# Layer-1 edges of a graph network: edge directions loaded and normalised once, cross product moved from GpSimd to VectorE

**Profiler page.** How to read it: one execution, slowest core, us unless ns; L and a number is a source line. 1 busy time by engine, 2 the same in 40 slices (tenths; PEclk the granted TensorE clock), 3 DMA queues, 4 the chain that set the end, 5 groups by cost and what they waited for, 6 DMA issues and landing times. The chain is left out here.

```text
span 5423.3 us, 117757 instructions
## 1 busy us (share of the span) xinstructions
PE 4064.8 (75%) x29310; PEld 3600.6 (66%) x29310; DVE 4347.9 (80%) x13650; ACT 2817.3 (52%) x8333; POOL 3229.1 (60%) x2946
## 2 busy tenths in 40 slices
PE   5676888888888888868878875666888477775767
PEld 4665777676777776756668764666787466665656
DVE  6887999999999999977777757999443387776998
ACT  5675555555555555539965535666322133334665
POOL 1112888888788888850048766666465477773322
PEclk8776888888888888979988875666677588887998
DMA  7997111111111111106643436777343223324555
GB/s 203 197 198 164 34 35 35 35 34 35 34 35 34 35 35 35 22 22 213 223 110 60 60 44 215 245 246 245 82 56 55 35 42 42 41 38 157 190 196 173
DMA packets 673464, 540.96 MB, mean 100 GB/s; under 512 B 357300, under 2 KB 527612, under 8 KB 672942
## 3 DMA queue, kind: packets, MB, share of 16 engines
q1 hardware_dynamic: 587166, 463.39, 30.5%
q0 software_dynamic: 86032, 73.97, 9.2%
HBM read 291.83 MB, written 245.21 MB: 99 GB/s over the span
## 5 line engine op out<-in xcount | busy, mean ns | idle before, releaser
L308 ACT ACTIVATE d_H<-d_X,d_shift,d_rstd 128x96 f32<-128x96 f32 (+2 forms) x2352 | 905.5, 464 | 535.2 <-DVE d_shift L303 533.5
L489 PE MATMUL d_psV<-K,d_H 128*96 128x128 f32 (+1 forms) x1568 | 310.9, 332 | 579.1 <-ACT d_H L308 576.9
L698 POOL DMA_INDIRECT e_X<-x,e_index x392 | 437.2, 1115 | 497.0 <-DMA e_index<-idx 357.6
L1677 ACT COPY e_OT<-e_psZ 128x512 f32<-128x512 f32 (+1 forms) x980 | 535.6, 583 | 245.1 <-PE e_psZ L1789 236.5
L1897 DVE TENSOR_TENSOR e_prod<-e_T,e_ak 128x2048 f32<-128x2048 f32 x294 | 654.4, 2281 | 4.7 <-issue 4.5
L1920 DVE TENSOR_REDUCE e_R<-e_prod 128x32 f32<-128x2048 f32 x294 | 653.2, 2278 | 0.0
L489 PEld LDWEIGHTS d_psV<-K,d_H 128*96 128x96 f32 (+1 forms) x1568 | 188.2, 148 | 662.8 <-ACT d_H L308 517.7
L1655 POOL TENSOR_TENSOR e_outer_v<-e_ak 128x1024 f32<-128x1024 f32 x294 | 608.0, 2470 | 0.7 <-PE e_psZ L1789 0.7
L1632 POOL TENSOR_TENSOR e_outer_p<-e_XA 128x1024 f32<-128x1024 f32 x294 | 570.6, 1969 | 7.5 <-PE e_psZ L1789 5.6
L249 DVE BATCH_NORM_STATS2 d_bn<-d_X 128x6 f32<-128x160 f32 (+1 forms) x1568 | 415.2, 313 | 137.2 <-DMA d_X<-x 69.4
L520 PE MATMUL d_psO<-W,d_HvT 96*128 96x96 f32 (+1 forms) x2352 | 461.0, 334 | 0.0
(11 more groups left out here) (232 smaller groups left out, 11756.1 us busy)
## 6 DMA issues: line engine op xcount, KB each, us to landing
d_X<-x SPq DMA_DIRECT2D x388, 320.0 KB, 3.1
x<-d_Y SPq DMA_DIRECT2D x194, 320.0 KB, 8.1
p<-d_Y SPq DMA_DIRECT2D x97, 384.0 KB
d_Pt<-p SPq DMA_DIRECT2D x97, 384.0 KB, 3.5
t<-e_zero SPq DMA_DIRECT2D x97, 320.0 KB
d_T<-t SPq DMA_DIRECT2D x97, 320.0 KB, 3.1
out<-d_Y SPq DMA_DIRECT2D x97, 320.0 KB
e_EQ<-same SPq DMA_DIRECT2D x388, 64.0 KB, 1.8
```

What stands on the lines that cost most here:

```text
L308: return nc.scalar.activation(out_ap, in_ap, ACT.Relu, bias=self.shift[0:n, b, q:q + 1], scale=self.rstd[0:n, b, q:q + 1])
L489: nc.tensor.transpose(psV[0:96, b % 2, q * n:(q + 1) * n], H[0:n, b, q // 2, at:at + 96], ident[0:n, 0:n])
L698: return pool.indirect_dma_start(out=out_ap, out_offset=None, in_=tab, in_offset=bass.IndirectOffsetOnAxis(ap=index, axis=0))
L1677: nc.scalar.copy(OT[:, t.slot % 2, h, :, 0:n], psZ[:, (h + 1) % 2, :].rearrange("p (c q) -> p c q", c=4)[:, :, 0:n]).then_inc(q["half_out" ...
```

**Old kernel.**

| what | value |
|---|---|
| median of three runs | 5416.88 us |
| profiled execution, own time | 5425.09 us |
| its span in the trace | 5423.3 us |
| busy over the span: TensorE, VectorE, ScalarE, GpSimd | 75%, 80%, 52%, 60% |
| window 2900 to 3000 us (layer-1 edges): TensorE, VectorE, ScalarE, GpSimd busy | 84.71, 77.25, 51.65, 80.13 us of 100 |
| granted TensorE clock in that window | 0.81 |
| DMA share in that window | 0.40 |

**Reference program.**

```python
rhat = edge_attr / jnp.linalg.norm(edge_attr, axis=-1, keepdims=True)     # edge_attr: 12500 x 3
sh1 = SQRT3 * rhat
w = jax.nn.relu(edge_feature @ W_fc1) @ W_fc2
w0, w1, w2, w3, w4 = jnp.split(w, [64, 128, 160, 192], axis=-1)
xs, xv = s[dst], v[dst]                                                    # 64 scalars, 32 vectors of 3
out0a = w0 * xs
out0b = w3 * (jnp.einsum('emi,ei->em', xv, sh1) * INV_SQRT3)
out1a = (w1 * xs)[:, :, None] * sh1[:, None, :]
out1b = w2[:, :, None] * xv
out1c = w4[:, :, None] * (jnp.cross(xv, sh1[:, None, :]) * INV_SQRT2)
tp = jnp.concatenate([out0a, out0b, out1a.reshape(E, -1), out1b.reshape(E, -1), out1c.reshape(E, -1)], axis=-1)
agg = jax.ops.segment_sum(tp, src, num_segments=N) / DENOM
```

**Modification.** The three direction components of all edges are loaded into one buffer, EV (128 partitions x 98 tiles x 3), by one transfer of the full tiles and one of the last, put at the head of SyncE's program of the layer-0 edges. At the start of the layer-1 edges VectorE squares, sums, inverts and scales all of them in seven instructions, with one square root on ScalarE; the steps read rhat and sh by tile, at an address that depends on the loop's register. The six small instructions of VectorE, ScalarE's root and the EA load of each step go. The cross product's three instructions move from GpSimd to VectorE; GpSimd keeps the gather and the add.

```diff
+        EV = outer.enter_context(nc.sbuf_tensor("EV", [P, tiles, 3], F32))
...
 # layer-1 edges, SyncE
-                        e.loads(sp, tile, rows_used(e), (q["sh"],), q["z_turned"])
+                        e.loads(sp, tile, rows_used(e), None, q["z_turned"])
 # GpSimd
-                            nc.gpsimd.tensor_tensor(ca[0:n], v[:, 1:4, :], repeat(sh[0:n, b, 2:5], 2, V), ALU.mult)
-                            nc.gpsimd.tensor_tensor(cb[0:n], v[:, 2:5, :], repeat(sh[0:n, b, 1:4], 2, V), ALU.mult)\
-                                .then_inc(q["pool_products"], 1)
-                            pool.wait_ge(q["pool_products"], t.n + 1)
-                            nc.gpsimd.tensor_tensor(CR[0:n, b], ca[0:n], cb[0:n], ALU.subtract).then_inc(q["cross"], 1)
...
 # VectorE, ahead of its steps
+                    nc.vector.tensor_tensor(SQ[:, :, :], EV[:, :, :], EV[:, :, :], ALU.mult).then_inc(q["squared"], 1)
...
+                    nc.vector.tensor_scalar(sh[:, :, 0:3], rhat[:, :, :], 3.0 ** 0.5, None, ALU.mult)
+                    nc.vector.tensor_scalar(sh[:, :, 3:5], rhat[:, :, 0:2], 3.0 ** 0.5, None, ALU.mult).then_inc(q["sh"], 1)
+                    dve.wait_ge(q["sh"], 1)
+
+                    def at(per_tile, t):
+                        return per_tile[0:t.rows, bass.ds(t.n, 1), :].rearrange("p a c -> p (a c)")
...
 # VectorE, in a step
-                            nc.vector.tensor_tensor(dp[0:n], XV[0:n, b, 0:3, :], repeat(rhat[0:n, b, :], 2, V), ALU.mult)\
-                                .then_inc(q["dot_products"], 1)
-                            nc.vector.reciprocal(rn[0:n, b:b + 1], root[0:n, b:b + 1]).then_inc(q["rn"], 1)
...
-                            nc.vector.tensor_tensor(sq[0:n], e.EA[0:n, b, 0:3], e.EA[0:n, b, 0:3], ALU.mult).then_inc(q["squared"], 1)
...
-                            nc.vector.tensor_scalar(rhat[0:n, b, :], a, rn[0:n, b:b + 1], None, ALU.mult).then_inc(q["rhat"], 1)
-                            nc.vector.tensor_scalar(sh[0:n, b, 0:3], a, rn[0:n, b:b + 1], 3.0 ** 0.5, ALU.mult, ALU.mult)
-                            nc.vector.tensor_scalar(sh[0:n, b, 3:5], a[:, 0:2], rn[0:n, b:b + 1], 3.0 ** 0.5, ALU.mult, ALU.mult)\
-                                .then_inc(q["sh"], 1)
...
-                            nc.vector.tensor_reduce(n2[0:n, b:b + 1], sq[0:n], AX_X, ALU.add).then_inc(q["n2"], 1)
+                            v, s5 = XV[0:n, b, :, :], at(sh, t)
+                            nc.vector.tensor_tensor(dp[0:n], v[:, 0:3, :], repeat(at(rhat, t), 2, V), ALU.mult).then_inc(q["dot_products"], 1)
+                            nc.vector.tensor_tensor(ca[0:n], v[:, 1:4, :], repeat(s5[:, 2:5], 2, V), ALU.mult)
+                            nc.vector.tensor_tensor(cb[0:n], v[:, 2:5, :], repeat(s5[:, 1:4], 2, V), ALU.mult).then_inc(q["products"], 1)
+                            dve.wait_ge(q["dot_products"], t.n + 1)
...
                             nc.vector.tensor_reduce(DT[0:n, b], dp[0:n].rearrange("p i u -> p u i"), AX_X, ALU.add).then_inc(q["dot"], 1)
+                            dve.wait_ge(q["products"], t.n + 1)
+                            nc.vector.tensor_tensor(CR[0:n, b], ca[0:n], cb[0:n], ALU.subtract).then_inc(q["cross"], 1)
...
 # layer-0 edges, SyncE, ahead of its steps
+                    sp.wait_ge(ev_set, 1)
+                    sp.dma_start(EV[:, 0:full_tiles, :], ea[0:full_tiles * P, EA3:EA64].rearrange("(t p) c -> p t c", p=P)).then_inc(ev_in, 16)
+                    if tiles > full_tiles:
+                        sp.dma_start(EV[0:last_edges, full_tiles, :], ea[full_tiles * P:E, EA3:EA64]).then_inc(ev_in, 16)
                     sweep(sp, tiles, full_tiles, last_edges, LAST, step)
+                    sp.wait_ge(ev_in, 16 * (1 if tiles == full_tiles else 2))
 # layer-0 edges, GpSimd
+                    nc.gpsimd.memset(EV[:, :, :], 1.0).then_inc(ev_set, 1)
```

More of the change, by code:

```diff
@@ L734, in loads @@
                     sp.dma_start(self.index[0:n, b, :], idx2[bass.ds(t.n * P, n), :]).then_inc(self.index_in[b], 16)
-                t = tile(self.ea_lag)
+                t = tile(self.ea_lag) if ea_used is not None else None
                 if t:
@@ L806, in layer1_edges @@
                 XS, XV = sb("XS", [P, NB, S]), sb("XV", [P, NB, 5, V])
-                n2, root, rn = sb("n2", [P, NB]), sb("root", [P, NB]), sb("rn", [P, NB])
-                rhat, sh = sb("rhat", [P, NB, 3]), sb("sh", [P, NB, 5])
-                sq, w1x, Wt = sb("sq", [P, 3]), sb("w1x", [P, S]), sb("Wt", [P, NB, 224])
+                SQ, N2 = sb("SQ", [P, tiles, 3]), sb("N2", [P, tiles])
+                rhat, sh = sb("rhat", [P, tiles, 3]), sb("sh", [P, tiles, 5])
+                w1x, Wt = sb("w1x", [P, S]), sb("Wt", [P, NB, 224])
                 ca, cb, dp = sb("ca", [P, 3, V]), sb("cb", [P, 3, V]), sb("dp", [P, 3, V])
@@ L815, in layer1_edges @@
                     "turned", "xt_out", "vt_out", "mixed", "hid_out", "xv_out", "filter", "filter_out",
-                    "squared", "n2", "root", "rn", "rhat", "sh", "pool_products", "cross", "dot_products", "dot", "w1x", "z_ready",
+                    "squared", "n2", "root", "rn", "rhat", "sh", "products", "cross", "dot_products", "dot", "w1x", "z_ready",
                     "z_turned", "z_out", "linear", "result")}
@@ L863, in _ @@
                 def _(act):
+                    act.wait_ge(q["n2"], 1)
+                    nc.scalar.activation(N2[:, :], N2[:, :], ACT.Sqrt).then_inc(q["root"], 1)
                     def step(tile):
@@ L899, in step @@
                             nc.scalar.copy(XV[0:n, b, 3:5, :], v[:, 0:2, :]).then_inc(q["xv_out"], 1)
[L900 to L904, removed]
                         t = tile(MAP)
@@ L985, in _ @@
                     nc.vector.tensor_copy(FC2[0:64, :], w("fc2")).then_inc(padded, 1)
+                    nc.vector.tensor_tensor(SQ[:, :, :], EV[:, :, :], EV[:, :, :], ALU.mult).then_inc(q["squared"], 1)
+                    dve.wait_ge(q["squared"], 1)
+                    nc.vector.tensor_reduce(N2[:, :], SQ[:, :, :], AX_X, ALU.add).then_inc(q["n2"], 1)
+                    dve.wait_ge(q["root"], 1)
+                    nc.vector.reciprocal(N2[:, :], N2[:, :]).then_inc(q["rn"], 1)
+                    dve.wait_ge(q["rn"], 1)
+                    nc.vector.tensor_tensor(rhat[:, :, :], EV[:, :, :], repeat(N2[:, :], 2, 3), ALU.mult).then_inc(q["rhat"], 1)
+                    dve.wait_ge(q["rhat"], 1)
+                    nc.vector.tensor_scalar(sh[:, :, 0:3], rhat[:, :, :], 3.0 ** 0.5, None, ALU.mult)
[3 more added lines that the diff above has]
+                        return per_tile[0:t.rows, bass.ds(t.n, 1), :].rearrange("p a c -> p (a c)")
                     def step(tile):
@@ L1003, in step @@
                             dve.wait_ge(q["w1x"], t.n + 1)
-                            dve.wait_ge(q["sh"], t.n + 1)
-                            nc.vector.tensor_tensor(zv[:, :, 0:S], repeat(w1x[0:n], 1, 3), repeat(sh[0:n, b, 0:3], 2, S), ALU.mult)
+                            nc.vector.tensor_tensor(zv[:, :, 0:S], repeat(w1x[0:n], 1, 3), repeat(at(sh, t)[:, 0:3], 2, S), ALU.mult)
                             dve.wait_ge(q["cross"], t.n + 1)
@@ L1029, in step @@
-                        if tr:
-                            n, b = tr.rows, tr.slot
-                            dve.wait_ge(q["root"], tr.n + 1)
-                            nc.vector.reciprocal(rn[0:n, b:b + 1], root[0:n, b:b + 1]).then_inc(q["rn"], 1)
[L1033 to L1040, removed]
-                            nc.vector.tensor_tensor(sq[0:n], e.EA[0:n, b, 0:3], e.EA[0:n, b, 0:3], ALU.mult).then_inc(q["squared"], 1)
@@ L1042, in step @@
[L1042 to L1046, removed]
-                            nc.vector.tensor_reduce(DT[0:n, b], dp[0:n].rearrange("p i u -> p u i"), AX_X, ALU.add).then_inc(q["dot"], 1)
[L1048 to L1056, removed]
-                            nc.vector.tensor_scalar(rhat[0:n, b, :], a, rn[0:n, b:b + 1], None, ALU.mult).then_inc(q["rhat"], 1)
-                            nc.vector.tensor_scalar(sh[0:n, b, 0:3], a, rn[0:n, b:b + 1], 3.0 ** 0.5, ALU.mult, ALU.mult)
-                            nc.vector.tensor_scalar(sh[0:n, b, 3:5], a[:, 0:2], rn[0:n, b:b + 1], 3.0 ** 0.5, ALU.mult, ALU.mult)\
-                                .then_inc(q["sh"], 1)
@@ L1061, in step @@
-                        if ts:
-                            n, b = ts.rows, ts.slot
-                            dve.wait_ge(q["squared"], ts.n + 1)
-                            nc.vector.tensor_reduce(n2[0:n, b:b + 1], sq[0:n], AX_X, ALU.add).then_inc(q["n2"], 1)
+                        t = tile(FILTER)
+                        if t:
+                            n, b = t.rows, t.slot
+                            dve.wait_ge(q["xv_out"], t.n + 1)
+                            if positive(t.n):
+                                dve.wait_ge(q["dot"], t.n)
+                            if positive(t.n):
```

(9 more changed lines are left out.)

**Forecast.** The prediction took VectorE to bound the layer-1 step at about 3.7 us after the change, TensorE close behind. 5417 us less 88 for the steps plus 20 for the load gave about 5350 us, range 5315 to 5400.

**Effect.** New time over old: 0.9979, so close to no change.

The changed kernel takes 5409.03 us (median of 20 runs, 5400.72 to 5416.27) against 5421.35 us for the kernel before (20 runs beside them): a ratio of 0.9979, 95% interval 0.9972 to 0.9986.

What follows compares the result with a forecast made beforehand.

Steps and rivals of the forecast that it cites:

- GpSimd's three pieces of work: Layer-1 edges: two indirect transfers and the cross product, done in turn on GpSimd, set the step of 4.62 us.
- VectorE's wait for the cross product: Layer-1 edges: VectorE stands 83.5 us over 98 tiles, 0.85 us a tile, for GpSimd's cross product; this would go.
- The step that failed: Layer-1 edges: the step would fall from 4.62 to about 3.7 us, set by VectorE.
- TensorE close behind: Layer-1 edges: TensorE, 84.71 of 100 us busy at a clock of 0.81, would be nearly as limiting as VectorE.
- 88 us: Layer-1 edges: the gain forecast from a step shorter by 0.9 us, over 98 tiles.
- VectorE's bargain: Layer-1 step: three products cost about 0.5 us; small scalings save 0.38, reciprocal, square and sum perhaps 0.2 us.
- gapless but for the one wait: Layer-1 edges: VectorE works through its list without a gap except 0.85 us a tile for the cross product.
- The load of all directions: Head of layer 0, ahead of its first tile's indices: some 12,500 pieces of 12 bytes, put at 20 us.
- 12 us for the pieces themselves: Load at the head of layer 0: 12,500 pieces at about 15 ns each over 16 engines; issuing might take longer.
- The feared case: Head of layer 0: the load runs as 98 small ones of 1.6 us, 157 us in all, ending at 5486 us.

**Why the prediction missed the size.**

**The main cause.** In the layer-1 edges each tile's result rows are added into a table by an indirect DMA that has to wait until the last tile's add has landed. That takes 1.56 us of issue and 2.86 us of landing, 4.4 us a tile. Before the change GpSimd needed 4.6 to 4.7 us a tile for gather, add and cross product, so the floor lay 0.2 to 0.3 us below and showed only where the phase drained. The change took the cross product out and the phase fell onto the floor: 4.47 us a tile. With the adds of odd tiles sent into a second table, so that two adds are under way at once, the changed kernel fell to 5286.51 us and 3.13 us a tile, without the price of adding the second table into the first; the same edit to the kernel before brought 21 us, and in its trace nearly all that the phase gained (27.6 of 31.0 us) lies in the drain.

**What sets the step, right half.** The prediction said that GpSimd's three pieces of work set the step and that VectorE's wait for the cross product would go. Both hold: the wait went from 83.5 us to 0.0, and with the cross product alone put back on GpSimd the time was 5422.27 us, level with the kernel before. The direction of the forecast rests on this.

**The step that failed.** The prediction let the tile fall from 4.62 to about 3.7 us, set by VectorE with TensorE close behind, and took 88 us for it. It asked what GpSimd would do less of, and left out what GpSimd would wait for next. The kernel's own program says that an add waits for the one before it to land, and the last six distances between adds in the trace of before, 4.43 us each with GpSimd doing nothing else, gave the size. The sum from those would have been (4.68 - 4.43) x 97 = 24 us for the adds. The trace shows 20.1 us there, at 4.47 us a tile, and another 4.4 us in the filling of the pipeline, which no sum had; that the phase as a whole became 24.4 us shorter is near the sum by luck. The freed time became a new wait: VectorE stands 87.1 us for gathered rows, because the gather comes behind the waiting add in GpSimd's order.

**VectorE's bargain.** The prediction took it that three wide products cost VectorE about what the six small instructions saved. That was close, and the addresses from a register showed no cost: the products still start 0.16 to 0.17 us apart. The 3.7 us that it gave VectorE for a tile were too many: with the chain of adds split, two dot products stood 3.16 to 3.18 us apart. One term was missing. In the kernel before VectorE's products beside GpSimd's cross product ran longer: from the start of the first instruction of Z to the end of its 192-wide product it took 1.15 us on average, and 0.80 us in the changed kernel, 0.35 us a tile less. And VectorE's list was not gapless but for the one wait: four smaller waits in the trace of before add up to 31 us, 0.3 us a tile. TensorE, which the prediction put close behind, did a tile in 3.2 us too, at a higher clock (last section). So with the chain split the change is worth 111 us, more than the 88 us of the prediction: that taking the cross product off GpSimd frees the step was right, behind a limit that it didn't look for.

**The load of all directions.** It was put at 20 us and costs 9.7 us: the first gather of layer 0 comes 12.42 us after the first memset instead of 2.69 us. With the load moved behind layer 0's steps the kernel took 5399.04 us, 10 us less, and the first gather came after 2.70 us. Most of the 9.7 us is SyncE's issue of the two transfers, 7.0 us, which the prediction allowed for beside 12 us for the pieces themselves. The feared case, one small load after the other for 157 us, didn't come: the 12,416 pieces of the full tiles went in as one transfer.

**The sum.** 24.4 us gained in the phase less 9.7 us at the start of layer 0 is 14.7 us in these two phases of the trace; the medians differ by 12 us.

The Trainium skill, page "DMA: Bandwidth & Descriptors", section "Anatomy of one DMA — SWDGE (gpsimd) path", says that most of the fixed cost of a transfer issued by GpSimd is waiting for the write's receipt at the target memory, and gives that cost as about 2.0 us. The trace agrees that the landing and not the issue is the larger part; its number here is larger, 2.86 us from the end of the issue to the next one, and that is the one to use. The same page, under "Rules for kernel authors", says to wait for the earlier DMA's semaphore when an accumulating DMA touches the same bytes. That is why the chain was broken by a second table and not by dropping the wait; no run here shows what would be lost.

**What to carry to other kernels.**

When an engine's list sets the step, work out before the change what that engine would wait for if it had less to do, above all on transfers that wait for their predecessor to land. Where a pipeline drains, the trace often shows such a floor by itself: here seven adds in a row with nothing else, 4.43 us apart. In such a step, work moved off the engine is worth little more than the distance to that floor; with the chain split first, the same move here is worth 111 us instead of 12, before the price of adding the two tables up. And a load that is needed two phases later belongs behind the first loads of the phase that it is put in, not ahead of them.

**What was not expected of the hardware.**

TensorE's granted clock was 0.81 to 0.91 in the two 100 us windows from 2900 to 3100 us of the kernels before and after. There TensorE stood for VectorE's Z in more than half of the steps, 35.5 us (before) and 34.2 us (after) between 2850 and 3050 us. With the chain of adds split these waits came to 3.8 us, TensorE was busy for 97.31 of 100 us, and it was granted 1.00, its upper level of 2.4 GHz, in every window of 50 us from 2850 to 3050 us. So the busy share of TensorE before the change (84.71 of 100 us at 0.81) overstated how near it was to its limit: with the chain split it did a tile in 3.2 us.

GpSimd's cross product took longer beside an add than alone. In the kernel before, while the pipeline filled and there were no adds yet, the first of its three instructions was recorded with 0.36 us; once it started while an add was still being issued, with 1.06 us:

```profile
2782.36 0.36 POOL L854 TENSOR_TENSOR e_ca<-e_XV,e_sh 128x96 f32<-128x96 f32 x1
...
2952.34 1.61 POOL L702 DMA_INDIRECT p<-e_R,e_uniq  x1 [0.30 <-DVE e_sh L1059]
...
2953.40 1.06 POOL L854 TENSOR_TENSOR e_ca<-e_XV,e_sh 128x96 f32<-128x96 f32 x1
```

In that trace it holds for all 98 tiles: 0.36 to 0.37 us for the 7 that started without an add beside them, 0.91 to 1.12 us for the 91 with one. VectorE's products beside it are not the reason: the 11 that ran beside an add and no product of VectorE still took 0.94 us on average. Spans on GpSimd are rough, and which part of the longer record is overlap was not tried.

VectorE's products, on the other hand, took longer beside those of GpSimd. While the pipeline of the kernel before filled, the 192-wide product of Z was recorded with 0.50 us beside a product of GpSimd (at 2785.25 us) and with 0.35 us without one (at 2799.51 us). Over the phase its mean fell from 454 ns to 351 ns when the cross product left GpSimd.
